# Gated cross-attention and FFN kernel: order of work and size of pieces in the first batch

### Which function is being tuned?

```python
def _L0_xattn_ref(pcd_up, pcd_down, Wq, Wk, Wv, Wskip):
    q = jnp.einsum('oc,bcn->bon', Wq, pcd_up)
    k = jnp.einsum('oc,bcm->bom', Wk, pcd_down)
    v = jnp.einsum('oc,bcm->bom', Wv, pcd_down)
    scale = jnp.sqrt(jnp.asarray(C, dtype=q.dtype))
    energy = jnp.einsum('bcn,bcm->bnm', q, k) / scale
    attention = jax.nn.softmax(energy, axis=-1)
    x = jnp.einsum('bnm,bcm->bcn', attention, v)
    skip = jnp.einsum('oc,bcn->bon', Wskip, pcd_up)
    return skip + x
...
x = x + jnp.tanh(g_xattn[0]) * _L0_xattn_ref(_layernorm(x, axis=-1), ctx_1024, Wq, Wk, Wv, Wskip)
x = x + jnp.tanh(g_ffn[0]) * _L0_ffn_ref(_layernorm(x, axis=-1), lora_A, lora_B, W, bias, lora_weights)
```

### Which lines change?

In the first batch only. DVE scales Wv and Wskip and makes the low half of Wv between the statistics of x, and the low half of Wskip and the scaled Wskip in step 0 behind the row scale; before, all of this stood behind the statistics or ahead of the first row sum. The first two pieces of u are made as four of 128 x 256, by columns. The V product of k = 2 runs behind G into the bank ps_s[0] and the one of k = 3 behind the energies of step 1; both were behind the energies of step 2. The evictions of V move to steps 1 and 2.

```diff
+            def gv_bank(b, k):
+                return ps_s[0] if (b, k) == (0, 2) else ps_g[k % 2]
...
+                def u_low_first(ct, half):
+                    cols = slice(half * 256, (half + 1) * 256)
+                    high, low = (s_uh, s_ul) if half else (s_uh_first, s_ul_first)
+                    pool.wait_ge(high, ct + 1)
+                    nc.gpsimd.tensor_tensor(ul[:, ct, cols], u32[:, ct, cols], uh[:, ct, cols],
+                                            ALU.subtract).then_inc(low, 1)
...
-                for i in range(4):
+                for half in range(2):
+                    for ct in range(CT):
+                        u_low_first(ct, half)
+                for i in (2, 3):
                     u_low(0, i)
...
+                def u_make_first(ct, half):
+                    cols = slice(half * 256, (half + 1) * 256)
+                    made, high = (s_u32, s_uh) if half else (s_u32_first, s_uh_first)
+                    nc.scalar.activation(u32[:, ct, cols], x_slots[0][:, ct, cols], ACT.Identity,
+                                         bias=nmr[:, 0, ct:ct + 1], scale=rstd[:, 0, ct:ct + 1]).then_inc(made, 1)
+                    act.wait_ge(made, ct + 1)
+                    nc.scalar.activation(uh[:, ct, cols], u32[:, ct, cols], ACT.Copy).then_inc(high, 1)
...
                 ctx_high(0)
+                act.wait_ge(s_wsc, 8)
+                for i in (1, 2):
+                    w_high(i)
...
-                for i in range(4):
-                    u_make(0, i)
-                act.wait_ge(s_wsc, 8)
-                for i in (1, 2):
-                    w_high(i)
+                act.wait_ge(s_nmr, 1)
+                for half in range(2):
+                    for ct in range(CT):
+                        u_make_first(ct, half)
+                act.wait_ge(s_ul_first, CT)
+                u_make(0, 2)
+                u_make(0, 3)
...
-                    if g == 2:
-                        gv_high(0, 2)
-                        gv_high(0, 3)
+                    if g in (1, 2):
+                        gv_high(0, g + 1)
...
                 ctx_low(0)
-                for i in range(1, STEPS - 1):
+                w_scale(slice(1, 3), 1)
+                stats_of(0, 1)
+                stats_of(0, 2)
+                dve.wait_ge(s_wsc, 8)
+                w_low(1)
+                for i in range(3, STEPS):
                     stats_of(0, i)
+                aggregate(0)
                 gv_low(0, 0)
-                stats_of(0, STEPS - 1)
-                aggregate(0)
+                shift(0)
                 gv_low(0, 1)
-                shift(0)
-                w_scale(slice(1, 3), 1)
-                dve.wait_ge(s_wsc, 8)
...
-                    if g == 0:
-                        for i in (1, 2):
-                            w_low(i)
-                        dve.wait_ge(s_wtl, 3)
-                        skip_scaled(0)
...
-                    if g == 2:
-                        gv_low(0, 2)
-                        gv_low(0, 3)
+                    if g in (1, 2):
+                        gv_low(0, g + 1)
...
+                    if g == 0:
+                        w_low(2)
                     p_low(g, 0)
                     p_low(g, 1)
+                    if g == 0:
+                        dve.wait_ge(s_wtl, 3)
+                        skip_scaled(0)
...
                 for k in range(2):
                     g_or_v(0, k)
+                pe.wait_ge(s_wtl, 2)
+                g_or_v(0, 2)
...
-                    if m % 2 == 0:
+                    if g == 0:
+                        pe.wait_ge(s_ul_first, CT)
+                    elif g == 1:
+                        pe.wait_ge(s_ul, CT)
+                    elif m % 2 == 0:
                         pe.wait_ge(s_ul, 8 * b + m + 2)
...
+                    if n == 0:
+                        pe.wait_ge(s_gv, 3)
...
-                    if g == 2:
-                        pe.wait_ge(s_wtl, 3)
-                        for k in (2, 3):
-                            pe.wait_ge(s_gv, k - 1)
-                            g_or_v(0, k)
+                    if g == 1:
+                        pe.wait_ge(s_gv, 1)
+                        g_or_v(0, 3)
```

More of the change, by code:

```diff
@@ L213, in flamingo_kernel @@
             s_gates_in = sem("s_gates_in")
+            s_u32_first = sem("s_u32_first")
+            s_uh_first = sem("s_uh_first")
+            s_ul_first = sem("s_ul_first")
             s_wt_ps = sem("s_wt_ps")
@@ L611, in gv_high @@
                     if k < 2:
-                        nc.scalar.activation(gh[:, b % 2, k, :], ps_g[k % 2][:, :], ACT.Copy,
+                        nc.scalar.activation(gh[:, b % 2, k, :], gv_bank(b, k)[:, :], ACT.Copy,
                                              scale=2.0 ** GV_EXP).then_inc(s_gvh, 1)
@@ L616, in gv_high @@
                         nc.scalar.activation(vh[:, b % 2, 2 * k - 4:2 * k - 2, :].rearrange("p t c -> p (t c)"),
-                                             ps_g[k % 2][:, :], ACT.Copy, scale=vscale[:, 0:1]).then_inc(s_gvh, 1)
+                                             gv_bank(b, k)[:, :], ACT.Copy, scale=vscale[:, 0:1]).then_inc(s_gvh, 1)
                 def u_make(b, i):
@@ L770, in gv_low @@
                     if k < 2:
-                        nc.vector.scalar_tensor_tensor(out=gl[:, b % 2, k, :], in0=ps_g[k % 2][:, :],
+                        nc.vector.scalar_tensor_tensor(out=gl[:, b % 2, k, :], in0=gv_bank(b, k)[:, :],
                                                        scalar=2.0 ** GV_EXP, in1=gh[:, b % 2, k, :],
@@ L776, in gv_low @@
                         nc.vector.scalar_tensor_tensor(
-                            out=vl[:, b % 2, rows, :].rearrange("p t c -> p (t c)"), in0=ps_g[k % 2][:, :],
+                            out=vl[:, b % 2, rows, :].rearrange("p t c -> p (t c)"), in0=gv_bank(b, k)[:, :],
                             scalar=vscale[:, 0:1], in1=vh[:, b % 2, rows, :].rearrange("p t c -> p (t c)"),
@@ L973, in g_or_v @@
                 def g_or_v(b, k):
+                    bank = gv_bank(b, k)
                     if k == 0:
@@ L977, in g_or_v @@
                         rows = slice(k * P, (k + 1) * P)
-                        split_product(ps_g[k % 2][:, :],
+                        split_product(bank[:, :],
                                       [((wt[:, 0, 0, t, rows], wt[:, 0, 1, t, rows]), (ctxh[:, t, :], ctxl[:, t, :]))
@@ L983, in g_or_v @@
                             rows = slice((2 * k - 4 + i) * P, (2 * k - 3 + i) * P)
-                            split_product(ps_g[k % 2][:, i * C:(i + 1) * C],
+                            split_product(bank[:, i * C:(i + 1) * C],
                                           [((ctxh[:, t, rows], ctxl[:, t, rows]),
```

### Where does the old version spend its time?

The page is one execution under the profiler, slowest core; times in us unless marked ns, Lnnn a source line. Parts: engine busy times, 40 slices in busy tenths (PEclk is TensorE's granted clock), DMA queues, the critical chain, the costliest instruction groups (busy, mean ns, idle before and its releaser), DMA issues.

```text
span 2203.9 us, 28474 instructions
## 1 busy us (share of the span) xinstructions
PE 2173.1 (99%) x10208; PEld 1013.5 (46%) x10208; DVE 1522.2 (69%) x2705; ACT 902.8 (41%) x1589; POOL 972.0 (44%) x715
## 2 busy tenths in 40 slices
PE   5999999999999999999999999999999999999999
PEld 2444444444444444454444444444544444444444
DVE  6888888888888888885545455554575656565653
ACT  5677767677767767662111111111341111111110
POOL 1112222222122222165444444454587767777776
PEclk8999999999999999999999999999999999999999
DMA  6677778887877777777777676767758767676763
GB/s 177 152 178 177 174 178 189 182 176 177 183 182 179 177 170 171 173 200 222 181 206 193 194 199 194 204 187 201 215 156 236 178 209 184 206 193 199 193 195 101
DMA packets 625100, 409.77 MB, mean 186 GB/s; under 512 B 524864, under 2 KB 542272, under 8 KB 624832
## 3 DMA queue, kind: packets, MB, share of 16 engines
q1 hardware_dynamic: 620352, 391.18, 69.8%
q10 hardware_dynamic: 4608, 16.78, 2.9%
HBM read 181.41 MB, written 100.66 MB: 128 GB/s over the span
## 4 chain that ended last, share of the span: by engine, by line
PE 92%; DVE 2%; issue 2%; ACT 2%; DMA 1%; POOL 0%; SPq 0%; ACTq 0%; POOLq 0%; DVEq 0%
PE ps_s L950 21%; PE ps_e L950 14%; PE ps_e L1492 10%; PE ps_e L1493 10%; PE ps_e L1494 10%; PE ps_g L1494 5%; PE ps_g L1493 5%; PE ps_g L1492 5%; PE ps_g L950 4%; PE ps_s L1493 3%; PE ps_s L1492 3%; PE ps_s L1494 3%; DVE uc L438 1%; ACT wc L1331 1%; POOL ul L567 0%
## 5 line engine op out<-in xcount | busy, mean ns | idle before, releaser
L1268 POOL TENSOR_TENSOR xr<-xr,run 128x512 f32<-128x512 f32 x256 | 354.5, 1395 | 307.4 <-DVE run L1426 232.4
L567 POOL TENSOR_TENSOR ul<-u,uh 128x512 f16<-128x512 f32 x128 | 158.9, 1246 | 615.5 <-ACT uh L632 509.3
L1492 PE MATMUL ps_e<-wc,uc 128*128 128x512 f16 x1024 | 388.1, 379 | 0.9 <-issue 0.6
L1494 PE MATMUL ps_e<-wc,uc 128*128 128x512 f16 x1024 | 388.1, 379 | 0.0
L1493 PE MATMUL ps_e<-wc,uc 128*128 128x512 f16 x1024 | 388.1, 379 | 0.0
L1364 ACT ACTIVATE un<-u32n 128x512 f16<-128x512 f32 x192 | 115.4, 626 | 506.1 <-DVE u32n L456 214.9
L950 PE MATMUL ps_s<-pt,vh 128*128 128x512 f16 x1024 | 305.8, 380 | 4.5 <-DMA pt<-pn 4.5
L461 DVE TENSOR_TENSOR un<-u32n,un 128x512 f16<-128x512 f32 x192 | 245.1, 1294 | 39.4 <-ACT un L1364 34.7
L651 ACT ACTIVATE pf<-ps_e,nbias,e_scale 128x512 f32<-128x512 f32 x256 | 198.5, 776 | 135.0 <-DVE nbias L792 134.9
L1440 DVE SCALAR_TENSOR_TENSOR xr<-ps_e,a_ffn,xr 128x512 f32<-128x512 f32 x64 | 48.0, 751 | 277.5 <-PE ps_e L1494 265.9
L809 DVE SCALAR_TENSOR_TENSOR pn<-pf,rinv,pn 128x512 f16<-128x512 f32 x256 | 180.9, 748 | 59.6 <-ACT pn L661 55.6
(11 more groups left out here) (156 smaller groups left out, 3635.7 us busy)
## 6 DMA issues: line engine op xcount, KB each, us to landing
xb<-in_x SPq DMA_DIRECT2D x64, 512.0 KB, 5.4
x_scratch<-xb SPq DMA_DIRECT2D x64, 512.0 KB, 4.4
u32n<-x_scratch SPq DMA_DIRECT2D x32, 1024.0 KB, 7.1
xr<-x_scratch SPq DMA_DIRECT2D x64, 512.0 KB, 6.7
acc_scratch<-xr SPq DMA_DIRECT2D x64, 512.0 KB, 5.0
xr<-acc_scratch SPq DMA_DIRECT2D x64, 512.0 KB, 7.0
out<-xr SPq DMA_DIRECT2D x63, 512.0 KB, 4.6
wscan<-in_L_ffn_W ACTq DMA_DIRECT2D x32, 512.0 KB, 4.0
```

What stands on the lines that cost most here:

```text
L567: nc.gpsimd.tensor_tensor(ul[:, ct, cols], u32[:, ct, :], uh[:, ct, cols], ALU.subtract).then_inc(s_ul, 1)
L1268: nc.gpsimd.tensor_tensor(o, o, run[:, h, :], ALU.add).then_inc(s_add, 1)
L1492: nc.tensor.matmul(bank[:, :], hi, wh, start=k == 0, stop=False)
L1494: ins = nc.tensor.matmul(bank[:, :], lo, wh, start=False, stop=k == HK - 1)
```

### What were the times without the change?

| what | value |
|---|---|
| device time, median of 3 | 2206.61 us |
| the profiled execution: its own time / its span | 2205.88 / 2203.9 us |
| PE busy over the span | 2173.1 us, 99% |
| PE busy, 0 to 26.7 us | 9.91 us |
| PE busy, 60 to 110 us | 50.00 us |
| PE busy, 110 to 200 us | 90.00 us |
| PE idle just before the first product of pt and vh, which starts at 49.14 us | 4.54 us |
| chain that ended last: share of PE | 92% |

### What did the forecast say?

The prediction took TensorE, busy 99% of the span, to bound the kernel. Its terms, 0.9 + 1.4 - 0.5 = 1.8 us earlier, led to a forecast of 2204.7 us, a gain of 0.09%, range 2202.6 to 2206.9 us.

### Faster or slower?

The edit hardly moved the run time (-0.12%).

The kernel takes 2203.68 us after the change (median of 22 executions, 2202.05 to 2206.27), against 2206.41 us before (median of 22, 2205.11 to 2208.55, taken beside it). The ratio is 0.9988 with a 95% interval of 0.9983 to 0.9994: 1.3 to 3.8 us less, most likely 2.7 us.

What follows compares the result with a forecast made beforehand.

Steps and rivals of the forecast that it cites:

- only idle or slow-clocked time of TensorE can give time: Whole kernel: TensorE is busy 99% of the span, so only its idle or slow-clocked stretches can give time.
- the halves of u save 1.6 us: First batch, first piece of u to first energies: 2.5 us in halves instead of 4.1 us.
- the later row shift costs 0.7 us: DVE in the first batch: weight scaling and a low half ahead of the aggregate make the shift some 0.7 us later.
- the row sum comes free of 1.4 us of weight work: First row sum: two low halves and the scaled Wskip no longer hold it, 1.4 us earlier.
- the scaled Wskip costs 0.5 us behind it: Behind the first row sum: the scaled Wskip delays the row maxima of step 1 by 0.5 us.
- the V products only fill idle time ahead of a wait: TensorE ahead of the wait for pt: moving V products gives nothing itself; only the transpose's landing counts.
- an extra of up to 1.3 us: First energies: if V behind G makes the clock rise sooner, about 1.3 us more; otherwise nothing is lost.
- The chain without it: Chain to the first transposed pt, without a clock gain: 0.9 + 1.4 - 0.5 = 1.8 us earlier.
- nothing is given back behind the wait: TensorE behind 49 us: it is full, so none of the 1.8 us is given back later.
- the transposes, issued at other moments, might land behind the loads of x: First steps: shifted waits in all following steps, about 2211.5 us; chance of slower by over 0.2% was 0.04.

### Why the time fell, and where the prediction was right or wrong

The 2.7 us come from the first batch, where TensorE waits 4.4 us for pt, the transposed softmax tiles of its first two steps, and behind that runs almost without a gap to the end. The main cause is that this wait ends earlier. The first product with pt came 33.32 us behind the first product of G (the first matrix that TensorE makes from ctx) before the change, and 31.79 us after it in one execution and 29.45 us in another. Two things bring it forward: less work stands on the chain to pt, and in some executions the first energies (the first products of u with G) run at full clock. How the 2.7 us divide between them isn't resolved; the medians give the shorter chain somewhat less than half.

The shorter chain: with both parts of the change that shorten it, but the V products put back in step 2, the kernel took 1.2 us and 0.9 us less than before in two series of 11, though the 95% interval of either series just reaches no change. With seven needless statistics put ahead of the first row sum of the changed kernel, 3.7 us on that chain by the trace, the time was 4.0 us above that of the changed one, or 3.4 us by its second series, so the end does follow this chain. That kernel's 1.3 us above the kernel before isn't resolved by itself.

TensorE's clock: with the V product behind G the mean granted clock was 0.9963, 0.0012 above that of the kernel before beside it. With V put back it was 0.9951, that of the kernel before, and 0.0007 above it in an earlier series. With discarded products in V's place it was 0.9964, so it is TensorE's activity that counts and not the moved work. In the profiled execution of the changed kernel the clock rose 2.7 us behind the first product of G, and after 5.1 us of idle time the first energies ran at 1.2 GHz. In another execution it rose 5.1 us behind it, the idle time was 3.3 us, and the first energies ran at 2.4 GHz, 0.22 us a product instead of 0.43 us; pt was used 2.3 us earlier there, 1.8 us by the clock and 0.6 us because GpSimd had begun its part of the row statistics without delay. This fits the Trainium skill, "TensorE: Matmul & The Clock Gate", Part 1, What's actually happening: activity releases a throttled clock, and where it is released varies from run to run. The traces here agree: in the five traces of kernels with nothing behind G the first energies began at 1.2 GHz each time; of the five traces with products behind G they began at 2.4 GHz in three, and in the other two, one of them the profiled execution of the changed kernel, at 1.2 GHz or just ahead of the fall to it.

How much of the 2.7 us is the clock's isn't settled. The whole change had 2.7 us and 2.1 us, the change without V's move 1.2 us and 0.9 us; the difference of some 1.2 to 1.5 us is as large as its uncertainty. The 22 executions of the changed kernel point the same way: the 5 with a mean granted clock of 0.995 or less took 2205.6 us on average, 1.0 us less than the average of the kernel before, and the 17 with 0.996 or more took 2203.6 us, 3.0 us less. But the first batch isn't the only place where the clock falls. All ten traces have a wait of 1.95 us in the FFN, just ahead of 984 us, and in five of them the clock is at 1.2 GHz for the 3.4 us behind it. The traces of the kernel before, of the changed kernel and of one kernel with V put back are among these five. In the profiled execution of the changed kernel the window is:

```profile
984.10:987.40 3.30, 3.30 (x9) 1.82 (x8) 3.30 (x5) 2.27 (x4) 1.35 (x2) 0.50 0.24 48
```

It takes 0.0008 off the mean clock. In time it should cost little, some 0.5 us by an estimate: half of 3.4 us is lost, but the other five traces have a wait of 1.2 us some 7 us behind the first one, which these lack. It doesn't go by where V stands, so the mean clock of a single execution can't be put down to the first batch alone; the four traces from the second chip are all without it.

Point by point:

- That only idle or slow-clocked time of TensorE can give time: right, its busy time is 2173.1 us before and after.
- That the halves of u save 1.6 us and the later row shift costs 0.7 us, 0.9 us net: right in kind, too large. From the shift to the first energies it was 1.3 us less. The shift came 0.9 us later behind G in the profiled execution, 0.35 us in the other seven traces that have DVE's new order, since in the first GpSimd began its rstd 0.7 us behind its input. Net 0.4 us in the first, and 1.0 us in the five others that have the halves of u too, that order, and nothing more put ahead of the energies.
- That the row sum comes free of 1.4 us of weight work: right, 3.30 us from the second row maximum before, 1.88 us after; with the new order of DVE and nothing else it was 1.88 us too.
- That the scaled Wskip costs 0.5 us behind it: 0.3 us, the path from row sum to pt went from 13.81 us to 14.10 us.
- That the V products only fill idle time ahead of a wait: this is the step that was mis-sized. As work they do, but by their place they also set the clock. The sum left that term at nothing, as an extra of up to 1.3 us, which is about what the medians leave for it. The chain without it was put at 1.8 us; it was 1.5 us in the trace and 0.9 to 1.2 us in the times with V put back. So the two misses partly cancel, and that the time came within 1 us of the forecast is in part luck: it was 2203.68 us where 2204.7 us was foretold, a gain of 2.7 us instead of 1.9 us.
- That nothing is given back behind the wait, as TensorE is full there: right on average, as 3.7 us of delay ahead of the row sum came through to the end as 3.4 to 4.0 us, but not in every execution. In the profiled one after the change pt came 1.96 us earlier than before, 0.87 us of it went into a longer stretch at 1.2 GHz behind the wait (half of that stretch is lost, 2.50 us instead of 1.63 us), and 1.52 us into gaps of TensorE in later batches (2.92 us instead of 1.40 us, all gaps between starts of products from 60 to 935 us that are over 0.26 us, less 0.22 us each). Together -1.96 + 0.87 + 1.52 = +0.43 us, beside +0.36 us of span measured. I had read 99% busy as no slack at all; TensorE's margin at the start of each batch is just thin.
- That the transposes, issued at other moments, might land behind the loads of x and make the kernel slower, 2211.5 us: it didn't happen. In the trace the one that ends the wait took 5.7 us to land, beside 5.9 us before, and the slowest of 22 executions took 2206.27 us.

Those gaps are waits for ul, or for the halves of ctx. In the trace of another execution of the changed kernel, taken on another chip, GpSimd's timeline is (start us, us, instruction, idle before):

```profile
146.87 1.16 POOL L574 TENSOR_TENSOR ul<-u,uh 128x512 f16<-128x512 f32 x1 [5.32 <-ACT uh L649]
147.99 0.20 POOL L587 TENSOR_TENSOR idle_pool<-minus_half 128x1 f32<-128x1 f32 x1
155.17 0.38 POOL L588 PARTITION_ALL_REDUCE cmaxa<-cmax  x1 [6.99 <-issue]
162.69 3.29 POOL L574 TENSOR_TENSOR ul<-u,uh 128x512 f16<-128x512 f32 x2 [7.15 <-issue]
```

Two pieces of ul are late behind the reduction, and the energies at 166.03 us wait 0.7 us for them. Over ten traces of eight kernels the gaps sum to 1.4 us (the one trace before) up to 4.3 us. Four kernels timed on one chip had 3.5 to 4.3 us, one of them the change without V's move, which had 2.8 us on another chip. Whether an earlier pt makes them larger is open: it was not tried apart, and there is one trace of the kernel before.

### What carries over to other kernels?

When one engine is 99% busy, look for its few real waits and follow the chain that ends each: here 1.4 us of weight work ahead of a row sum, which an average over the span doesn't show, came off a chain that the end follows. Work moved into a busy engine's idle time isn't free or worthless by that alone: a product placed ahead of a gap can keep TensorE's clock up for what comes behind it, though here it did so in three traces of five, so read the granted clock on both sides. And expect the parts of a 0.1% gain to be visible in the stages of a trace long before they are in the time; a single execution of this kernel scatters by 4 us.

### What did the runs show of the hardware?

- The clock state survives a gap of 3.3 us in one execution (granted 1.00 from 21.6 to 45.5 us, with idle time from 23.1 us on), and is at 1.2 GHz behind one of 5.1 us in another. In the kernel with discarded products it was full behind a gap of 3.7 us, fell after 6 products though TensorE had not paused, and rose again in the energies of step 1, from 30.24 us on. In the FFN it fell behind a wait of only 1.95 us in five traces of ten, and not in the other five.
- GpSimd takes 5.9 to 7.7 us, start to start, from a small tensor_tensor to a partition_all_reduce, and 7.1 to 10.5 us from that to the next tensor_tensor, in each of fifteen batches of ten traces. The rows themselves are 0.2 us and 0.4 us, and there is no other row between; 13 of the 150 ways back end in a wait for ScalarE. The Trainium skill, "GPSIMD Engine Reference", 2.1 Instruction dispatch, has about 6 us for a first call to freshly loaded code; the way to the reduction agrees with that (6.2 to 6.6 us on average). No row tells whether code is loaded there.
- GpSimd's first rstd started 0.1 us behind its input in most traces, but 0.7 us and 1.4 us behind it in two, without a row that says why.
